# Four graph layers: part of the row gathers of the last two layers moved from GpSimd's indirect transfers to one-hot products on TensorE

**Trace summary.** One profiled execution on the slowest core, in us unless ns is written; L12 is line 12 of the kernel. 1 busy time (PEld: TensorE's weight loads), 2 busy tenths in 40 slices (PEclk: granted clock), 3 DMA queues, 4 the chain that ended last, 5 costly groups with the idle time before them and its releaser, 6 DMA issues.

```text
span 4885.8 us, 51734 instructions
## 1 busy us (share of the span) xinstructions
PE 2468.6 (51%) x13254; PEld 1903.1 (39%) x13255; DVE 2796.0 (57%) x5344; ACT 929.0 (19%) x1626; POOL 3058.5 (63%) x2994
## 2 busy tenths in 40 slices
PE   5994214665667749876665555430000068723323
PEld 4993113542333429863334444420000046523323
DVE  7778927654667758887777999860000754401111
ACT  0221100043445525544341000010000001100000
POOL 7678778877774656654433777746777101077775
PEclk9765557986788865555555555555555555555555
DMA  3000011045566788889994777620001000000001
GB/s 103 4 3 2 2 31 20 11 163 193 214 239 261 280 308 291 290 279 421 413 407 142 213 218 210 182 56 11 13 12 13 3 0 0 3 12 12 12 12 12
DMA packets 194565, 619.74 MB, mean 127 GB/s; under 512 B 85116, under 2 KB 111480, under 8 KB 181336
## 3 DMA queue, kind: packets, MB, share of 16 engines
q0 software_dynamic: 125792, 321.71, 22.6%
q1 hardware_dynamic: 68600, 295.92, 15.6%
HBM read 353.71 MB, written 263.74 MB: 126 GB/s over the span
## 4 chain that ended last, share of the span: by engine, by line
POOL 40%; DVE 20%; issue 16%; PE 12%; DMA 9%; ACT 2%; POOLq 1%; DVEq 0%; SPq 0%; ACTq 0%
POOL arena L805 9%; POOL rec_dram L720 9%; DMA arena<-z_dram,arena 8%; POOL arena L787 7%; POOL arena L693 7%; PE psum L1411 4%; POOL msg_dram L736 3%; POOL arena L750 3%; DVE arena L2012 2%; DVE psum L1811 2%; DVE arena L1811 2%; POOL arena L763 2%; DVE arena L1828 2%; PE psum L1229 1%; PE psum L1112 1%
## 5 line engine op out<-in xcount | busy, mean ns | idle before, releaser
L750 POOL DMA_INDIRECT arena<-z_dram,arena x416 | 427.7, 1028 | 359.1 <-DVE arena L1849 151.7
L763 POOL DMA_INDIRECT arena<-z_dram,arena x416 | 435.8, 1048 | 227.7 <-issue 135.2
L805 POOL DMA_INDIRECT arena<-x_dram,arena x416 | 449.7, 1081 | 186.4 <-issue 126.5
L787 POOL DMA_INDIRECT arena<-x_dram,arena x416 | 418.6, 1006 | 188.8 <-issue 130.9
L1677 DVE TENSOR_TENSOR arena<-arena 128x512 f32<-128x512 f32 (+1 forms) x251 | 228.4, 910 | 534.4 <-PE psum L1168 533.0
L693 POOL DMA_INDIRECT arena<-in_x_dram,arena x392 | 445.2, 1136 | 119.5 <-issue 119.5
L720 POOL DMA_INDIRECT rec_dram<-arena x392 | 430.6, 1098 | 142.0 <-issue 127.1
L736 POOL DMA_INDIRECT msg_dram<-arena x392 | 398.8, 1017 | 126.8 <-issue 117.9
L1168 PE MATMUL psum<-arena 128*128 128x32 f32 x832 | 180.1, 401 | 418.2 <-DMA arena<-x_dram,arena 418.2
L1168 PEld LDWEIGHTS psum<-arena 128*128 128x128 f32 x832 | 178.4, 332 | 421.3 <-issue 421.3
L1339 PE MATMUL psum<-arena 128*128 128x32 f32 x832 | 188.1, 402 | 295.9 <-DVE arena L1823 295.9
(11 more groups left out here) (277 smaller groups left out, 6316.8 us busy)
## 6 DMA issues: line engine op xcount, KB each, us to landing
z_dram<-arena SPq DMA_DIRECT2D x100, 1600.0 KB, 5.8
z_dram<-arena SPq DMA_DIRECT2D x100, 800.0 KB, 14.6
arena<-key_dram SPq DMA_DIRECT2D x52, 512.0 KB, 5.2
arena<-z_dram,arena POOLq DMA_INDIRECT x832
arena<-x_dram,arena POOLq DMA_INDIRECT x832, 2.4
msg_dram<-arena SPq DMA_DIRECT2D x17, 416.0 KB, 4.8
arena<-msg_dram SPq DMA_DIRECT2D x1, 7072.0 KB, 21.2
arena<-in_x_dram,arena POOLq DMA_INDIRECT x392, 2.5
```

The costliest lines, as they stand in the source:

```text
L750: pool.indirect_dma_start(g_ring[r % 2][:, j, :], None, z2_dram, bass.IndirectOffsetOnAxis(idx_of[:, at:at + 1], 0))\
L763: pool.indirect_dma_start(g3_ring[r % 2][:, j, :], None, z3_dram, bass.IndirectOffsetOnAxis(idx_of[:, at:at + 1], 0))\
L787: pool.indirect_dma_start(fetch2[h][:, j * D:(j + 1) * D], None, x2_dram, bass.IndirectOffsetOnAxis(dst_i[:, t:t + 1], 0), bounds_check=NP ...
L805: pool.indirect_dma_start(xs[:, t, :], None, x3_dram, bass.IndirectOffsetOnAxis(src_d_i[:, t:t + 1], 0), bounds_check=NP - 1, oob_is_err=F ...
```

**Starting point.**

| | before |
|---|---|
| time, median of 3 (lowest to highest) | 4884.1 us (4875.8 to 4884.8) |
| profiled execution: its own time / span | 4888.3 / 4885.8 us |
| busy: PE / DVE / ACT / POOL | 2468.6 / 2796.0 / 929.0 / 3058.5 us |
| mean granted TensorE clock, share of full speed | 0.595 |
| DMA queue of the indirect transfers | 125,792 packets, 321.7 MB |
| shares of the chain that ended last | POOL 40%, DVE 20%, issue 16%, PE 12%, DMA 9% |

**Reference program.**

```python
def _L2_gnn_ref(x, edge_index, beta, W1, b1, W2, b2):
    n = x.shape[0]
    dst, src = edge_index[0], edge_index[1]
    edge_msg = relu(x[src]) + 1e-7
    alpha = _edge_softmax(beta * edge_msg, dst, n)   # softmax over the edges of each node, per feature
    h = segment_sum(edge_msg * alpha, dst, num_segments=n)
    return relu(h @ W1 + b1) @ W2 + b2

def _L3_gnn_ref(feat, eps, edge_src, edge_dst):
    neigh = segment_sum(feat[edge_src], edge_dst, num_segments=feat.shape[0])
    return (1.0 + eps) * feat + neigh

x = _layernorm(x + _L0_gnn_ref(...))
x = _layernorm(x + _L1_gnn_ref(...))
x = _layernorm(x + _L2_gnn_ref(x, edge_index, ...))
x = _layernorm(x + _L3_gnn_ref(x, eps, src, dst))
```

**Change tried.** In the third layer groups 1, 4, 7, ... 25 and in the fourth chunks 10, 11 and 12 are no longer fetched by GpSimd. A node number is split into node mod 512 (the key) and node div 512 (0 to 6). Keys are stored transposed and loaded broadcast; VectorE compares them with four rows of 128 node numbers (one-hots of 512 nodes in bf16); TensorE multiplies these with x, split into three bf16 parts (`quad_parts`), 4 x 3 products of 7 x 32 = 224 columns for each tile; VectorE picks the right 32 of the 224 by a mask and a reduction. In the third layer the loops are written out, as the order now differs by group. In the fourth the chunks come in the order of `chunk_order`. Key preparation is added in the first two layers (a third key in `look_rows`, and `rows9`).

```diff
+QW, QH = 4, 7
+L2_GROUPS = range(1, 26, 3)
+L3_CHUNKS = (10, 11, 12)
...
+        def chunk_order():
+            done, order = 0, []
+            per = FCH // G
+            for k, c in enumerate(POOL_CHUNKS):
+                more = -(-len(L3_UNITS) * (k + 2) // (len(POOL_CHUNKS) + 1)) - done
+                order.append(("look", range(done, done + more)))
+                if done // per < (done + more) // per:
+                    order.append(("add", L3_CHUNKS[(done + more) // per - 1]))
+                done += more
+                order.append(("add", c))
+            return order
...
# SP
+            for l, n in enumerate(L2_GROUPS):
+                if l >= 2:
+                    sp.wait_ge(s.look_oh, LOOK2 + G * (l - 1))
+                for c in range(4):
+                    at = 2 * TS + c * NQ + n * G
+                    sp.dma_start(keys2[l % 2][:, c, :, :].rearrange("p u n -> p (u n)"),
+                                 key_dram[at:at + G, :].rearrange("t n -> (t n)").partition_broadcast(P))\
+                        .then_inc(s.look_loaded[l % 2], 16)
...
# POOL
-            for g in range(NQ // G):
-                h = g % 2
-                if g >= 2:
-                    pool.wait_ge(s.m_turned, g - 1)
-                    pool.wait_ge(s.x_kept, g - 1)
+            for k, g in enumerate(POOL_GROUPS):
+                h = k % 2
+                if k >= 2:
+                    pool.wait_ge(s.m_turned, POOL_GROUPS[k - 2] + 1)
+                    pool.wait_ge(s.x_kept, POOL_GROUPS[k - 2] + 1)
...
-            for t in range(TS):
+            for t in [c * FCH + j for c in POOL_CHUNKS for j in range(FCH)]:
...
# PE
+            def find_quads(base, u, one_hots, parts):
+                pe.wait_ge(s.look_oh, base + u + 1)
+                pe.wait_ge(s.t_picked, base + u - 1)
+                found = mat(bank((2, 6)[u % 2], 2), 2 * P)
+                for j in range(G):
+                    for q in range(QW):
+                        for k in range(3):
+                            last = pe.matmul(found[:, j, 0:QH * D], one_hots[u % 2][:, q, j, :], parts[:, k, :, q, :],
+                                             start=q + k == 0, stop=q == QW - 1 and k == 2, skip_group_check=True)
+                last.then_inc(s.t_found, 1)
...
+            pe.wait_ge(s.k_used, NQ // G)
+            find_quads(LOOK2, 0, quad_oh2, xp2)
+            for u, (n, q) in enumerate(L2_UNITS):
+                if u + 1 < len(L2_UNITS):
+                    find_quads(LOOK2, u + 1, quad_oh2, xp2)
+                if q == 1:
+                    turn_messages(n - 1)
+                if q == 3:
+                    turn_messages(n)
+                    if n + 1 < NQ // G:
+                        turn_messages(n + 1)
...
+            for what, which in chunk_order():
+                if what == "look":
+                    for u in which:
+                        find_quads(LOOK3, u, quad_oh3, xp3)
+                    continue
+                if which in L3_CHUNKS:
+                    pe.wait_ge(s.t_picked, LOOK3 + (L3_CHUNKS.index(which) + 1) * (FCH // G))
+                else:
+                    pe.wait_ge(s.x3_fetched[which], 16 * FCH)
+                for g in range(which * FCH // LG, (which + 1) * FCH // LG):
+                    add_last(k, g)
+                    k += 1
...
# DVE
+            def quad_one_hots(base, u, keys, to, loads):
+                dve.wait_ge(*loads)
+                dve.wait_ge(s.t_found, base + u - 1)
+                for q in range(QW):
+                    last = ts(to[u % 2][:, q, :, :], keys, iota_q[:, q:q + 1], None, ALU.is_equal)
+                last.then_inc(s.look_oh, 1)
...
+            def quad_pick(base, u, to, mask, picked):
+                dve.wait_ge(s.t_found, base + u + 1)
+                found = mat(bank((2, 6)[u % 2], 2), 2 * P)[:, :, 0:QH * D]
+                link(tt(picked, found.rearrange("p t (h f) -> p t f h", f=D),
+                        mask.unsqueeze(2).to_broadcast([P, G, D, QH]), ALU.mult))
+                link(red(to, picked, AX.X, ALU.add))
+                dve.sem_inc(s.t_picked, 1)
...
+            l2_one_hots(0)
+            for u, (n, q) in enumerate(L2_UNITS):
+                if u + 1 < len(L2_UNITS):
+                    l2_one_hots(u + 1)
+                if q == 1:
+                    fetched_messages(n - 1)
...
+                quad_pick(LOOK2, u, mat(group_rows(n)[:, q * P:(q + 1) * P], D), in_quad2[:, q * G:(q + 1) * G, :],
+                          quad_pick2)
+                if q == 3:
+                    make_messages(n)
+                    if n + 1 < NQ // G:
+                        fetched_messages(n + 1)
```

More of the change, by code:

```diff
@@ L252, in build_gnn @@
     z3_dram = dram("z3_dram", [NP * ENTRIES, 2 * D])
-    key_dram = nc.dram_tensor("key_dram", [2 * TS, P], BF16, kind="Internal").ap()
+    key_dram = nc.dram_tensor("key_dram", [4 * TS, P], BF16, kind="Internal").ap()
     x2_dram = dram("x2_dram", [NP, D])
@@ L287, in build_gnn @@
         iota_p1 = take(1)
+        iota_q = take(QW)
         wid = [take(TS // G).bitcast(I32) for _ in range(3)]
@@ L395, in build_gnn @@
         zw2 = take(3 * 960 + 2 * 640)
-        look_rows = take(8 * P // 2).bitcast(BF16).rearrange("p (k b n) -> p k b n", k=2, b=4)
+        look_rows = take(12 * P // 2).bitcast(BF16).rearrange("p (k b n) -> p k b n", k=3, b=4)
         xr += [mat(take(CH * MSGW), MSGW) for _ in range(XR0, XR)]
         assert top[0] <= WORDS - KEEP
-        look_lo = big_b[:, 0:TS].bitcast(BF16).rearrange("p (k t) -> p k t", k=2)
+        look_lo = big_b[:, 0:3 * TS // 2].bitcast(BF16).rearrange("p (k t) -> p k t", k=3)
         look_i = big_a[:, 0:TS].bitcast(I32)
@@ L436, in build_gnn @@
         cmsg3 = [cmsg[2 * h] for h in range(2)]
+        key9_i, key9 = take(TS).bitcast(I32), take(TS // 2).bitcast(BF16)
+        rows9 = mat(take(4 * P // 2).bitcast(BF16), P)
         assert top[0] <= WORDS - KEEP
@@ L448, in build_gnn, with take3 @@
         turning = top[0]
+        xp2 = big_b[:, 0:3 * QH * QW * D // 2].bitcast(BF16).rearrange("p (k h q f) -> p k h q f", k=3, q=QW, f=D)
+        look2 = [big_a[:, 0:4 * G * D], big_a[:, 4 * G * D:8 * G * D]]
+        hi2_i, hi2 = big_a[:, 8 * G * D:8 * G * D + 16].bitcast(I32), big_a[:, 8 * G * D + 16:8 * G * D + 32]
+        in_quad2 = mat(big_a[:, 8 * G * D + 32:8 * G * D + 32 + 16 * QH], QH)
+        left2 = mat(big_a[:, 0:NW * D], D)
+        keys2 = [arena[:, WORDS - OHS + 8 * h * P:WORDS - OHS + 8 * (h + 1) * P].bitcast(BF16)
+                 .rearrange("p (c u n) -> p c u n", c=4, n=P) for h in range(2)]
+        free = turning + 2 * G * P
+        quad_oh2 = [arena[:, free + 8 * h * P:free + 8 * (h + 1) * P].bitcast(BF16)
+                    .rearrange("p (q t n) -> p q t n", q=QW, n=P) for h in range(2)]
+        free += 16 * P
+        quad_pick2 = arena[:, free:free + G * D * QH].rearrange("p (t f h) -> p t f h", t=G, h=QH)
+        assert free + G * D * QH <= WORDS - OHS
+        at3 = [WORK]
+        def take3(n):
+            at3[0] += n
+            assert at3[0] <= WORK + SEG
+            return arena[:, at3[0] - n:at3[0]]
+        xp3 = take3(3 * QH * QW * D // 2).bitcast(BF16).rearrange("p (k h q f) -> p k h q f", k=3, q=QW, f=D)
+        left3 = mat(take3(NW * D), D)
+        keys3 = [take3(8 * P).bitcast(BF16).rearrange("p (u t n) -> p u t n", u=4, n=P) for _ in range(2)]
+        quad_oh3 = [take3(8 * P).bitcast(BF16).rearrange("p (q t n) -> p q t n", q=QW, n=P) for _ in range(2)]
+        quad_pick3 = take3(G * D * QH).rearrange("p (t f h) -> p t f h", t=G, h=QH)
+        hi3_i, hi3 = take3(FCH).bitcast(I32), take3(FCH)
+        in_quad3 = mat(take3(FCH * QH), QH)
         k_ring = [take(G * P) for _ in range(2)]
@@ L534, in planes_after, with fetched_before, group_rows @@
             return [n for n in range(len(PLANES)) if Z3_FROM + n * (2 * RS - Z3_FROM) // len(PLANES) == r]
+        def fetched_before(n):
+            return len([m for m in range(n) if m not in L2_GROUPS])
+        POOL_GROUPS = [n for n in range(NQ // G) if n not in L2_GROUPS]
+        L2_UNITS = [(n, u) for n in L2_GROUPS for u in range(G)]
+        L3_UNITS = [(c, u) for c in L3_CHUNKS for u in range(FCH // G)]
+        POOL_CHUNKS = [c for c in range(TS // FCH) if c not in L3_CHUNKS]
+        LOOK2, LOOK3 = RS, RS + len(L2_UNITS)
+        def group_rows(n):
+            return fetch2[fetched_before(n) % 2] if n not in L2_GROUPS else look2[L2_GROUPS.index(n) % 2]
+        def chunk_order():
[8 more added lines that the diff above has]
+                order.append(("add", c))
+            assert done == len(L3_UNITS)
+            return order
         def xs_q(q):
@@ L607, in _ @@
             sp.wait_ge(s.look_kept, 1)
-            for k in range(2):
+            for k in range(3):
                 rows = key_dram[k * TS:(k + 1) * TS, :]
@@ L636, in _ @@
             load_products(zw3, conv_w, D)
-            sp.wait_ge(s.look_stored, 64)
```

(147 more changed lines are left out.)

**Forecast.** The prediction took GpSimd's gathers, one per tile, to bound both layers. From 4884 us it took 100 (third layer) and 118 (fourth) and added 4 for keys, parts and transposes: 4670 us, range 4615 to 4750.

**Outcome.** Change in run time: -5.9%.

The changed kernel takes 4594.1 us (median of 4 runs, 4581.3 to 4600.2) against 4881.1 us: ratio 0.9414, 95% interval 0.9397 to 0.9431. The profiled execution took 4598.4 us, its span is 4596.6 us.

What follows compares the result with a forecast made beforehand.

Steps and rivals of the forecast that it cites:

- What bounds the kernel: Third and fourth layers: GpSimd bounds both, issuing one gather per tile; 416 gathers take 575 us in each.
- The price of a lookup: TensorE, both layers: 0.19 to 0.22 us per matmul, 9.0 to 10.3 us per lookup of four tiles.
- the third layer's sum: Third layer: nine rounds of 44 to 48 us after the key changes, ending near 3720 instead of 3819, 100 us saved.
- 1.383 us per gather: GpSimd, third and fourth layers: 575 us for 416 gathers, 1.383 us per tile.
- The fourth layer: Fourth layer: GpSimd needs 443 us, PE 216 to 247 plus 180 and nearly keeps up; 118 of 133 us saved.
- Costs elsewhere: Extra keys, splitting x into three bf16 parts and early transposes: perhaps 4 us added.
- the key changes would end some 7 us later: Third layer: lookups can't start before the key changes end at 3305 us, some 7 us later with the change.
- The other side: Both layers: weight loads not hidden, 14.4 us per lookup, third 70 us late, fourth saves 50, about 4905 us; slower 0.04.

**Why the prediction was wrong in size.**

The measured outcome, 0.9414 of the time or 287 us less, has one main cause: GpSimd's pace of one gather per 1.3 to 1.4 us sets the end of both stages, before and after, and 240 of 832 gathers are gone. That is worth 190 us in the third layer (9 groups of 16 gathers, 21.2 us a group) and 135 us in the fourth (96 gathers), of which 34 us are given back at the two ends of the third layer. Giving 32 gathers back in the fourth layer cost 42.5 us between its first and last gather; doubling all of TensorE's new work cost 15 us in all.

- **What bounds the kernel.** The prediction named GpSimd's gathers. Right: in the fourth layer TensorE's additions waited 134 us for gathers, GpSimd never for TensorE; in the third GpSimd waited for TensorE once, 48.5 us before its restart.
- **The price of a lookup.** Put at 9.0 to 10.3 us for four tiles, from the second layer's lookups at the low clock. (Those start every 0.22 to 0.24 us with 234 columns; scaled to 224 columns and 48 matmuls that is 10.1 to 11.0 us, so the prediction's figure was a little low by its own working.) It measured 4.9 to 6.6 us, as the clock rises within a burst. The price was nearly twice too high, but most of the time wasn't missed there: with every lookup done twice, 9.6 us for four tiles, the kernel took 4603 us, not 4670. Of the 76 us between forecast and result about 15 hang on the price.
- **The step that failed: the third layer's sum.** Nine rounds of 44 to 48 us were charged one after the other behind the key changes, up to 3720 us. Two things were wrong in it. First, GpSimd's share: of its 17 groups two are fetched while the key changes run, so 15 remain, 15 x 21.2 = 318 us, not nine times two groups. Second, the round: three turned groups filled the 7 to 8 us that the estimate had left beside the lookups, but PE's bursts in them last 0.6 to 1.1 us each; with lookups at 9.6 us a round took 39.5 us, less than GpSimd's 42.4 for two groups. So GpSimd's 15 groups set the end and TensorE's rounds lie beside them: from the key changes' end 20 us to the restart (3312.4 to 3332.2), 318 us of gathers, 17 us to the scan at 3667.7 us. (The 318 us could be had from the trace before; the 20 and the 17 are read from the one after.) The forecast saved 100 us, the trace 155; with lookups at the forecast's price it was still 140.
- **A smaller error in the same place.** 1.383 us per gather came from dividing the whole stage by 416, with GpSimd's idle 26.8 us in it. Without them it is 21.2 / 16 = 1.32 us. In the fourth layer, which has no such wait, 1.38 us was right: a gather there takes 1.08 us on average, 1.01 in the third.
- **The fourth layer.** The forecast took 118 of 133 us, for fear that PE would only nearly keep up. Its own terms don't give the missing 15 us: lookups and additions made 396 to 427 us, GpSimd's gathers 443. As the kernel ran, PE kept up with room (134 us of waiting); with doubled lookups, at the forecast's price, it waited only 7 us and ended 7.5 us later behind the last gather, and the layer took 3.8 us more. So the fear was right at that price, and its cost put too high. The stage gained 139 us: 135 from the gathers, 4 behind the last one, whose landing took 2.4 instead of 7.3 us; that was not foreseen.
- **Costs elsewhere.** 4 us were allowed for keys, parts and transposes. The stretches outside the two stages lost 1.7 and 3.3 us. That the key changes would end some 7 us later was right: 7.1 us, of which VectorE's splitting of x is some 5 (3236.3 to 3241.4). Not in the sum were GpSimd's later restart and the longer way out of the stage, 22 and 12 us. Most of the 22 are three lookups, 16.6 us, that stand in TensorE's order ahead of the first turning, for which GpSimd waits; with a third of each lookup left out the wait was 4.1 us shorter. Turning the first group ahead of these lookups was not run.
- **The other side.** The strongest way to a slower kernel was that weight loads might not hide behind 224 columns, 0.3 us per matmul. They hid: with lookups doubled, 192 matmuls, each with its own 128x128 weights, took 19.25 us, 0.10 us each.

What stays open: whether the kernel would have held 4594 us had the clock stayed low throughout. The doubled lookups cost what single ones would cost then, which speaks for a loss of about 15 us, but turning wasn't slowed with them.

**What to carry to other kernels.**

Where work is taken from the engine that sets the pace, and given to one that idles beside it, count what is left for the first engine from the moment at which it can run freely, and ask of the second only whether its round is shorter; adding the two, or counting again what was fetched ahead, hides gain. Take the price of one piece from the stretch in which the engine runs steadily, not from a stage's length that has a wait in it. What such a move still costs lies at the stage's two ends, where the second engine's work has nothing to hide behind (22 and 12 us here); look there at what the first engine waits for, and at what stands ahead of it in the second engine's order.

**What the runs showed of the hardware.**

The clock that TensorE is granted rises inside a burst of lookups, and falls back in the gaps. One such burst of the changed kernel and the start of the next: us, busy us of PE (count), of weight loads (count), granted clock as a share of 2.4 GHz, DMA share, GB/s.

```profile
3486.20:3488.00 1.80, 1.80 (x10) 1.49 (x11) 0.50 0.27 64
3488.00:3490.00 2.00, 2.00 (x15) 1.66 (x14) 0.58 0.78 206
3490.00:3492.00 2.00, 2.00 (x23) 1.94 (x21) 1.00 0.14 34
...
3496.00:3497.40 1.40, 1.40 (x16) 1.21 (x13) 1.00 0.10 15
3504.80:3506.00 1.20, 1.20 (x7) 0.97 (x8) 0.50 0.15 12
```

Between the last two rows PE turned two groups (0.60 and 1.09 us) and else stood idle.

At 0.50 (1.2 GHz) some 10 matmuls of 224 columns start in 1.8 us; at 1.00 (2.4 GHz) nearly twice as many start in the same time (a matmul that reaches over an edge is counted on both sides of it). Over the third layer's lookups (3314 to 3655 us) the mean is 0.78; with doubled lookups, where PE has next to no gaps, it is 0.99. In the kernel before, the second layer's lookups take about 2 us at a time, between additions of 3.6 us and gaps of about 4 us, and the clock stayed at 0.50 (us, then busy us and count of PE, weight loads, VectorE, ScalarE and GpSimd, the clock, DMA share, GB/s):

```profile
2702.60:2730.00 27.40, 16.81 (x144) 15.78 (x144) 26.34 (x61) 0.00 (x0) 21.28 (x21) 0.50 0.78 240
```

So the price read there was one at the low clock, and the changed kernel's lookups ran mostly at the high one. What in these stretches makes the difference isn't shown.

The Trainium skill, page "TensorE: Matmul & The Clock Gate", section "Back-to-back issue gap", gives, for what it calls the isolated gap between matmuls of N columns, N / 1.2 ns at the low clock and N / 2.4 + 2.5 at the high one, by which an estimate for 224 columns is 187 and 96 ns. The trace agrees, though these matmuls come in a stream: 100 ns at the high clock (19.25 us for 192), and about 180 ns at the low one (1.8 us for 10). Each of these matmuls has its own 128x128 weights, and a load takes at least 95 ns, some 18.2 of the 19.25 us for 192, so the loads run beside the matmuls.
